# A graph attention stage: the first head's logit row made by TensorE, two two-part tiles and four rectified rows per head

## The diff under test

`SPLIT` has two tiles instead of one, `SOFT` four instead of three. Each tile's `e_dst` of the first head is kept as a column (`ed_own`); TensorE multiplies the identity by that column broadcast, which gives the row on all partitions (`spread_row`), and ScalarE copies it to `drow` twice, the second time by 0.2 (`row_out`). The load of that row from scratch is gone; all others stay. Constants are set earlier, and some waits move.

```diff
-SPLIT = (1,)
-SOFT = (4, 7, 9)
+SPLIT = (2, 6)
+SOFT = (4, 6, 8, 10)
...
+        ed_own = s32[:, o:o + T]
...
+        soft_steps = [s for s in range(2 * T) if s % T in SOFT]
...
             if t in SOFT:
-                e = (hh + SOFT.index(t)) % 2
+                e = soft_steps.index(s) % 2
...
+        ROW = ((3, 0, 4), (2, 4, 8), (1, 8, T))
...
             sp.wait_ge(ay_done, T)
-            load_d(0, 0)
             load_d(1, 1)
...
                 for k in range(len(SOFT)):
-                    b = (h + k) % 2
+                    b = (h * len(SOFT) + k) % 2
                     pool.wait_ge(relu_part, len(SOFT) * h + k + 1)
                     nc.gpsimd.dma_start(E[:, b, :], drow[:, h % 2, 1, :], accum_op=ALU.add).then_inc(soft_landed[b], 16)
...
+            def row_out(n):
+
+                bank, t0, t1 = ROW[n]
+                i, w = t0 * P, min(t1 * P, N) - t0 * P
+                act.wait_ge(row_ps, n + 1)
+                for c, gain in enumerate((1.0, LEAK)):
+                    nc.scalar.activation(drow[:, 0, c, i:i + w], ps[:, bank, 0:w], ACT.Copy, scale=gain).then_inc(row_ready, 1)
+
             tiles(act, project_out, 2)
+            act.wait_ge(ay_done, T)
+            row_out(0)
             x2T_out(T - 1, 0)
+            row_out(1)
+            row_out(2)
             wh_out(T - 2, 1)
-            wh_out(T - 1, 0)
...
-                k = SOFT.index(t)
-                u = hh * T + SOFT[0] if k == 2 else (hh - 1) * T + SOFT[k + 1]
+                i = soft_steps.index(s)
+                u = soft_steps[i - 2] if i >= 2 else soft_steps[i - 2] - 2 * T
                 if u >= 0 or not first:
                     act.wait_ge(p_ready, hp * 2 * T + u + 1)
-                act.wait_ge(ld_d[hh], 16 * (hp + 1))
-                nc.scalar.activation(E[:, (hh + k) % 2, :], drow[:, hh, 0, :], ACT.Relu, scale=1.0 - LEAK,
+                if first and hh == 0:
+                    act.wait_ge(row_ready, 2 * len(ROW))
+                else:
+                    act.wait_ge(ld_d[hh], 16 * (hp + hh))
+                nc.scalar.activation(E[:, i % 2, :], drow[:, hh, 0, :], ACT.Relu, scale=1.0 - LEAK,
                                      bias=es_pair[:, s:s + 1]).then_inc(relu_part, 1)
...
+                    if first and s == 0:
+                        wh_out(T - 1, 0)
+                        act.wait_ge(wh_ready, T)
...
+                v.tensor_scalar(ed_own[:, bass.ts(t, 1)], ps[:, 6 + b, H:H + 1], back2[:, 1:2], None, ALU.mult)
                 v.tensor_scalar(ed[:, 0:H], ps[:, 6 + b, H:2 * H], back2[:, 1:2], None, ALU.mult)
...
                     if t == 0:
-                        dve.wait_ge(ld_d[hh], 16 * (hp + 1))
+                        if first and hh == 0:
+                            dve.wait_ge(row_ready, 2 * len(ROW))
+                        else:
+                            dve.wait_ge(ld_d[hh], 16 * (hp + hh))
+                    if first and s == 1:
+                        dve.wait_ge(ed_stored, 16 * 2)
+                        v.memset(PR1[:, N:NP], 0.0).then_inc(pad_ready, 1)
+                        dve.wait_ge(ed_ps, T)
+                        v.memset(ps[64:P, 7, :], 1.0).then_inc(pad_ready, 1)
                     if t in SOFT:
-                        k = SOFT.index(t)
+                        i = soft_steps.index(s)
                         dve.wait_ge(g_ready, n)
-                        dve.wait_ge(soft_landed[(hh + k) % 2], 16 * (3 * hp + (hh * len(SOFT) + k) // 2 + 1))
+                        dve.wait_ge(soft_landed[i % 2], 16 * (len(SOFT) * hp + i // 2 + 1))
...
+            def spread_row(n):
+
+                bank, t0, t1 = ROW[n]
+                for t in range(t0, t1):
+                    last = mm(ps[:, bank, bass.ts(t - t0, P)], ed_own[:, t:t + 1].broadcast_to([P, P]), ident[:])
+                last.then_inc(row_ps, 1)
+
             tiles(pe, ay, 2)
+            pe.wait_ge(ay_read, T - 1)
+            spread_row(0)
             turn_x2(T - 1, 0)
             logits(T - 2, 1)
             turn_ed(T - 3, 0)
+            pe.wait_ge(ay_read, T)
+            spread_row(1)
             logits(T - 1, 0)
             turn_ed(T - 2, 1)
+            pe.wait_ge(x2T_ready, T - 1)
             turn_ed(T - 1, 0)
+            spread_row(2)
             project(T - 2, 1)
             project(T - 1, 0)
-            pe.wait_ge(wh_ready, T)
             pe.wait_ge(ed_ready, T)
...
+                    if first and s == 1:
+                        pe.wait_ge(wh_ready, T)
```

More of the change, by code:

```diff
@@ L189, in build @@
         ed = s32[:, o:o + P]
-        assert o + P <= T * NP
+        o += P
+        ed_own = s32[:, o:o + T]
+        assert o + T <= T * NP
         E = at32[:, 6 * N + NP:8 * N + NP].rearrange("p (b i) -> p b i", b=2)
@@ L267, in build @@
         ed_stored = sem("ed_stored")
+        row_ps, row_ready = sem("row_ps"), sem("row_ready")
         ld_d = [sem(f"ld_d{b}") for b in range(2)]
@@ L302, in build @@
         hard = [s for s in range(2 * T) if s % T not in SOFT]
-        assert len(hard) % 4 == 0
+        soft_steps = [s for s in range(2 * T) if s % T in SOFT]
+        assert len(hard) % 2 == 0
         def score_buf(s):
@@ L667, in take_pt @@
                     nc.scalar.activation(PT[:, s % 2, :], src, ACT.Copy).then_inc(pt_ready, 1)
-            act.wait_ge(pad_ready, 7)
-            act.wait_ge(wh_ready, T)
+            act.wait_ge(pad_ready, 6)
             def leaky(hp, s):
@@ L692, in exps @@
                         act.wait_ge(pt_ps, n - 1)
+                    if first and s == 1:
+                        act.wait_ge(pad_ready, 8)
                     nc.scalar.activation(PR[s % 2][:, 0:N], src, ACT.Exp, scale=-1.0, bias=top).then_inc(p_ready, 1)
+                    if first and s == 0:
+                        wh_out(T - 1, 0)
+                        act.wait_ge(wh_ready, T)
                     if not (first and s == 0):
@@ L1106, in _ @@
             v.memset(ed, 0.0)
+            v.memset(Wh[:, :, :, HD:HW], 1.0).then_inc(pad_ready, 1)
+            v.tensor_scalar(wh_sc[:, 0:1], sig2[:, 0:1], WH_GAIN, None, ALU.mult).then_inc(pad_ready, 1)
+            v.tensor_scalar(wh_sc[:, 1:2], r_sig2[:, 0:1], 1.0 / WH_GAIN, None, ALU.mult).then_inc(pad_ready, 1)
+            v.memset(wh_parts[:, :, 0, HD:HW], 0.0).then_inc(pad_ready, 1)
+            v.memset(wh_parts[:, :, 1, HD:HW], 1.0).then_inc(pad_ready, 1)
             tiles(dve, ln1, 2)
@@ L1115, in _ @@
             dve.wait_ge(ay_done, T)
-            ch(v.memset(Wh[:, :, :, HD:HW], 1.0))
             v.memset(PR0[:, N:NP], 0.0).then_inc(pad_ready, 1)
@@ L1122, in _ @@
             dve.wait_ge(mask_ready, T)
[L1123 to L1131, removed]
+            dve.wait_ge(pad_ready, 6)
+            KG = 1 + len(hard) + 2 * (2 + 2 * len(SPLIT))
             def take_enc(ch, h, bank, t0, nt):
@@ L1202, in scores @@
                 if first:
-                    ch(v.nop())
+                    for _ in range(1 + 2 * sum(u >= TA for u in SPLIT)):
+                        ch(v.nop())
                 assert ch.n == KG
```

## What the kernel has to compute

```python
Wh = jnp.einsum('nf,hfd->hnd', x, W)              # 8 heads of 64 columns
e_src = jnp.einsum('hnd,hd->hn', Wh, a1)
e_dst = jnp.einsum('hnd,hd->hn', Wh, a2)
e = jax.nn.leaky_relu(e_src[:, :, None] + e_dst[:, None, :], 0.2)
e = jnp.where(adj[None] > 0, e, -9e15)
att = jax.nn.softmax(e, axis=-1)
h = jnp.einsum('hnm,hmd->hnd', att, Wh)
```

## Baseline

| what | value |
|---|---|
| time, median of 3 runs (lowest to highest) | 967.8 us (964.85 to 969.64) |
| the profiled execution: its time, its span | 967.23 us, 965.4 us |
| mean granted TensorE clock, share of full | 0.981 |
| busy: TensorE, VectorE, ScalarE, GpSimd | 94%, 73%, 46%, 4% |
| loop over heads, L1573 products, first to last start | 349.2 to 654.3 us |
| VectorE leaky sum L1178; mask and maximum L1181 | 1.63 us; 1.57 us each |
| VectorE low part L1154 | 1.62 us each |
| ScalarE exponential L693; transpose out L667; rectified row L681 | 1.42 us; 1.34 us; 1.42 us each |
| ScalarE idle before L667, mostly for the transposes L1588 | 33.7 us over the 8 heads |
| ScalarE eviction of 128x512 (L634) | 0.60 us each |

### Profiler output for the unedited kernel

One profiled execution on the slowest core, in us unless ns is written; L12 is line 12 of the kernel. 1 busy time (PEld: TensorE's weight loads), 2 busy tenths in 40 slices (PEclk: granted clock), 3 DMA queues, 4 the chain that ended last, 5 costly groups with the idle time before them and its releaser, 6 DMA issues.

```text
span 965.4 us, 16096 instructions
## 1 busy us (share of the span) xinstructions
PE 910.4 (94%) x6107; PEld 613.8 (64%) x6107; DVE 700.3 (73%) x1388; ACT 443.5 (46%) x439; POOL 41.4 (4%) x52
## 2 busy tenths in 40 slices
PE   5999999999999779999999999998998999999994
PEld 2444444444455379999999999995444665565541
DVE  5797975217556498898989988968597566776774
ACT  4682450110111168988988989885422212112110
POOL 0020000000000000100100000000000100000000
PEclk9999989999999969999999999999999999999998
DMA  9879120014220363433432434121000011121110
GB/s 360 339 164 343 42 77 0 0 38 150 75 69 29 90 204 103 88 88 86 107 98 57 115 86 86 32 54 58 0 1 1 31 40 40 41 79 40 40 51 17
DMA packets 23500, 82.53 MB, mean 85 GB/s; under 512 B 2627, under 2 KB 4035, under 8 KB 23454
## 3 DMA queue, kind: packets, MB, share of 16 engines
q1 hardware_dynamic: 19422, 62.38, 18.0%
q0 software_dynamic: 4032, 19.52, 10.4%
HBM read 58.46 MB, written 3.91 MB: 65 GB/s over the span
## 4 chain that ended last, share of the span: by engine, by line
PE 64%; DVE 17%; issue 7%; DMA 6%; ACT 4%; SPq 1%; DVEq 0%; ACTq 0%; POOL 0%
PE ps L1485 20%; PE ps L1433 17%; PE ps L1573 12%; PE ps L1588 7%; DMA r_s<-in_adjT_dram 3%; PE ps L1618 2%; DVE r_s L954 2%; PE ps L1405 1%; DMA r_at<-r_at 1%; PE ps L1719 1%; DVE r_at L1178 1%; DMA r_xs<-in_adj_dram 1%; DVE bns L935 1%; DVE r_at L921 1%; DVE r_st L1154 1%
## 5 line engine op out<-in xcount | busy, mean ns | idle before, releaser
L1573 PE MATMUL ps<-r_s,r_st 128*128 (+2 forms) x1760 | 200.5, 270 | 0.0
L1573 PEld LDWEIGHTS ps<-r_s,r_st 128*128 128x128 f32 (+1 forms) x1760 | 197.4, 189 | 0.9
L1181 DVE CUSTOM_DVE_ANT_0 r_at<-r_at,r_s 128x1354 f32<-128x1354 f32 x88 | 137.7, 1565 | 7.7 <-issue 3.8
L667 ACT ACTIVATE r_st<-ps 128x1408 f32<-128x1408 f32 x80 | 107.2, 1340 | 33.7 <-PE ps L1588 33.3
L1178 DVE SCALAR_TENSOR_TENSOR r_at<-r_at,es_pair 128x1354 f32<-128x1354 f32 x64 | 104.1, 1627 | 10.3 <-DMA r_at<-e_dst_rows 5.6
L1485 PE MATMUL ps<-r_y,r_s 128*128 (+3 forms) x924 | 107.1, 277 | 0.8 <-DVE r_s L1299 0.8
L1485 PEld LDWEIGHTS ps<-r_y,r_s 128*128 128x128 f16 x924 | 69.0, 98 | 38.0 <-DVE r_s L1299 1.0
L1485 PE MATMUL ps<-r_at 128*128 128x512 f16 x363 | 81.8, 385 | 3.1 <-DVE r_at L1329 3.1
L1433 PE MATMUL ps<-r_xs,r_s 128*128 128x512 f16 x363 | 81.2, 388 | 1.9 <-DVE r_xs L1006 1.9
L1433 PE MATMUL ps<-r_y,r_at 128*128 128x512 f16 x363 | 80.0, 379 | 0.0
L800 ACT ACTIVATE r_s<-r_s,nmax,k 128x1354 f32<-128x1354 f32 x11 | 16.7, 1516 | 119.2 <-DVE nmax L1324 119.2
(11 more groups left out here) (264 smaller groups left out, 1182.2 us busy)
## 6 DMA issues: line engine op xcount, KB each, us to landing
r_at<-r_at POOLq DMA_DIRECT2D x24, 677.0 KB, 5.3
r_st<-in_adj_dram SPq DMA_DIRECT2D x22, 677.0 KB, 4.0
r_at<-e_dst_rows SPq DMA_DIRECT2D x8, 1354.0 KB, 7.2
r_s<-in_adjT_dram SPq DMA_DIRECT2D x3, 2112.0 KB, 21.6
r_st<-in_adj_dram SPq DMA_DIRECT2D x6, 704.0 KB, 9.6
r_xs<-in_adj_dram SPq DMA_DIRECT2D x5, 704.0 KB, 11.4
r_y<-in_xT_dram SPq DMA_DIRECT2D x4, 704.0 KB, 11.3
out_dram<-r_x SPq DMA_DIRECT2D x10, 256.0 KB
```

The costliest lines, as they stand in the source:

```text
L667: nc.scalar.activation(PT[:, s % 2, :], src, ACT.Copy).then_inc(pt_ready, 1)
L1181: v.tensor_tensor_reduce(out=dst, in0=dst, in1=mask[:, t, :], scale=-1.0, scalar=BIG, op0=ALU.add, op1=ALU.min, accum_out=top).then_inc(g_ ...
L1573: last = mm(ps[0:w, bank, c0:c0 + HW], PT[:, s % 2, j * P:j * P + w], Wh[:, j, bass.ts(h, 1), :].rearrange("p h d -> p (h d)"), start=(j = ...
```

## Forecast, written ahead of the run

The prediction took VectorE's memory waits to bound the entry and TensorE to set the loop's pace. 967.8 - 6.5 (entry) - 4.8 (loop) gave 956.5, say 957 us, with 949 to 966 us eight times in ten.

## Timing with the edit

The edit cost 0.81% of the run time.

| | before | changed kernel |
|---|---|---|
| time, median of 6 runs each | 968.13 us | 975.64 us (974.88 to 976.24) |
| ratio to before, 95% interval | | 1.0081 (1.0063 to 1.0099) |
| span of the profiled execution | 965.4 us | 973.1 us |
| first transposes of the heads (TensorE) start | 343.47 us | 335.89 us |
| VectorE is done with head 0 | 377.15 us | 373.89 us |

The kernel became 0.8% slower; 957 us was forecast. The table splits it: the heads start 7.6 us earlier, 3.3 us of that is left when head 0 is done, and then each of seven heads takes 1.97 us more, 13.8 us in all. The end of the loop is thus 10.6 us later. The part behind it starts 7.4 us later (its first product L1618 at 657.9 us before, L1661 at 665.3 us now), because TensorE has a shorter backlog when VectorE is done: its last transposes started 6.4 us behind VectorE's end before, and 2.9 us now.

A forecast was written before the change was run, and what follows sets the result against it.

The forecast's parts named there:

- The entry: Entry to the attention heads: two VectorE memory waits, 8.35 us, go; 1.9 us of new work stays; gain about 6.5 us.
- The loop: Heads' loop, TensorE setting the pace: one more two-part tile per head saves 6.5 us over eight heads, less 1.7 us.
- The 1.7 us taken off: Loop: deduction from its gain because each low part now stands behind a reduction that needs an accumulating DMA (7.0 us).
- The way named for a slower end: Loop: chain about 13 us per four tiles; DMAs slowing each other 1.5 us give about 978 us; slower by over 0.5%: 0.10.

## Review

### Why the prediction was wrong

In the words used here, a hard tile is one whose scores VectorE makes itself (a leaky sum of 1.63 us, then a reduction of 1.57 us); for a soft tile ScalarE and an accumulating DMA make them, and VectorE has only the reduction. A two-part tile has a high part, which ScalarE copies out of PSUM, and a low part of 1.62 us, which VectorE makes from it.

**The entry, forecast as a gain of 6.5 us: right in its mechanism; its size is not settled.** The two waits of VectorE for the stored and reloaded row (2.77 and 5.58 us) left, and in the changed kernel its first score came 8.5 us earlier. With the first head's row from TensorE as the only change the kernel took 961.1 us against 969.4 us, a gain of 8.3 us whose interval (0.9881 to 0.9947 of the time) holds the forecast; the two profiled executions differ by 4.0 us only. What the forecast did not see: the first accumulating DMA then took 11.4 us to release VectorE, and VectorE's waits for such DMAs in the first head grew from 4.7 us to 7.7 us; a wait of 1.6 us for a high part and 0.6 us of constants came to it. At the end of head 0 only 3.3 us of the 8.5 us were left in the changed kernel. With the row alone it was 4.25 of 7.5 us; about 1.5 us more came in its other seven heads (37.91 us each instead of 38.12 us), and no run shows why.

**The loop, forecast as a gain of 4.8 us: wrong; it lost 13.8 us over the seven heads measured.** The step that failed took TensorE as the pace of the loop also after the change. It counted VectorE's work as a swap, one score of 1.63 us out and one low part of 1.62 us in, and therefore as free. The busy time indeed changed little (VectorE is busy for 243.9 us in seven heads after the change, 239.9 us before), but VectorE works in program order, and the order was not looked at.

**The main cause.** The low part of each two-part tile stood behind the short reduction of a soft tile and ahead of a hard tile. VectorE reached it before ScalarE had copied the high part, waited 1.6 us each time (23.0 us in seven heads, 2.1 us before), and then had 3.2 us of leaky sum and reduction ahead of the next maximum. So 6.4 us passed between two reductions, and 8.2 us over two tiles, where TensorE needs 3.6 us for one. In seven heads exponentials waited 38.5 us for VectorE (5.5 us before), TensorE stood still for 21.4 us (3.1 us before), and VectorE with its waits set the pace at 40.09 us per head instead of 38.12 us. The evidence is one edit: with the soft tiles at 5, 6, 9 and 10 instead of 4, 6, 8 and 10, and no instruction per head more or fewer, the kernel took 956.5 us (0.9875 of before) instead of 975.6 us (1.0081 of before), at 37.79 us per head; 16.1 us of this lie in the seven heads, and the two stretches around the low parts, 1.0 and 1.4 us shorter, make up the 2.3 us of a head where they were measured. The edit also moves two of ScalarE's four rectified rows, with their DMAs, one tile later; VectorE's order was not changed alone.

**The 1.7 us taken off for low parts that stand behind an accumulating DMA: the wrong wait.** VectorE waited 1.4 us in seven heads for those DMAs. What it waited for was the high part, from ScalarE.

**The way named for a slower end, a loop of rectified row, DMA, reduction and exponential: not the cause.** With four soft tiles and one two-part tile the kernel took 960.9 us at 37.97 us per head. Nor is a second two-part tile a loss in itself, as the 956.5 us show. But the loop's forecast gain of 0.6 us per head (4.8 / 8) was not reached even with the tiles well placed: 37.79 us is 0.33 us less than before, and only 0.12 us less than the 37.91 us with the row alone; VectorE still waited 10.9 us for the high parts. That the well placed kernel took 956.5 us, about what was forecast for the changed one, is thus in part chance: its loop gave less than forecast.

### What to carry to other kernels

When work is swapped on an engine that is not the bottleneck, add up not only its busy time but also the longest stretch between two results that others wait for, with every wait that its program order puts into that stretch; if that is longer than the bottleneck's period and the buffers cannot bridge it, the bottleneck changes. Place an instruction that waits for another engine behind long work of its own and ahead of short work, and mind whatever else stands there, such as reading out results. Which tiles take the special path can then be worth more than how many do: here two numbers of a list made the difference between 975.6 and 956.5 us.

### What the runs showed of the hardware

An accumulating DMA of 677 KB that took 7.0 us from its start to VectorE's release in the loop took 11.4 us at the entry, in the changed kernel (339.31 to 350.73 us) and with the row alone (340.63 to 352.08 us). In the changed kernel four loads had been issued within the 3.2 us ahead of it, one of 1024 KB that took 11.5 us to land and one of 256 KB that took 14.5 us among them. From 340.39 to 347.3 us the DMA engines' mean share in the trace was 0.82 and more, against 0.44 in the loop. In the kernel before, where the same four loads were issued over 8 us ahead of the first accumulating DMA (the last at 336.99 us, the DMA at 345.73 us), VectorE did not wait for that DMA at all. No run took these loads away, so that they are the reason was only argued. The Trainium skill, page "DMA: Bandwidth & Descriptors", section "Queues, rings and completion order", says that each DMA engine takes turns among the queues for which it has work, packet by packet; the trace agrees in so far as the accumulating DMA on one queue and the last two loads on the other were under way together and took 11.4, 11.5 and 14.5 us, but it does not show the turns.

TensorE's clock at the entry was not the same in all kernels. In the kernel before it was granted 0.50 (1.2 GHz) from 343 to 350 us. In the changed kernel TensorE stood still for 3.14 us ahead of the second head tile's transposes, and then ran at a granted clock of 0.50 (1.2 GHz) from 340.39 to 347.3 us. With the soft tiles at 5, 6, 9 and 10 no rectified row stands ahead of the second exponential; TensorE stood still for 2.19 us there, and the granted clock stayed at 1.00 (2.4 GHz) from 335.5 to 347 us. Eleven transposes took 2.61 us at the lower level and 1.42 us at the higher. That kernel was done with head 0 at 369.53 us, and the changed one at 373.89 us; that the clock is part of the reason is not shown, since VectorE's own waits account for it: from its first score to the end of head 0 VectorE took 38.95 us instead of 43.85 us, and waited 3.4 us for accumulating DMAs and 0.9 us for a high part instead of 7.7 and 1.6 us. The windows, the changed kernel first (length; busy time and instructions of TensorE, its weight loads, VectorE, ScalarE and GpSimd; granted clock, DMA share, GB/s):

```profile
340.39:343.00 2.61, 2.61 (x13) 2.61 (x13) 2.57 (x4) 2.48 (x2) 0.00 (x0) 0.50 0.82 199
343.00:347.30 4.30, 4.30 (x22) 4.30 (x22) 1.19 (x2) 3.97 (x3) 0.86 (x1) 0.50 1.07 316
```

```profile
339.07:340.50 1.43, 1.43 (x13) 1.39 (x13) 1.39 (x3) 1.43 (x2) 0.00 (x0) 1.00 0.99 331
340.50:347.00 6.50, 6.50 (x57) 6.26 (x57) 6.41 (x10) 6.50 (x6) 1.91 (x2) 1.00 1.04 315
```
